# Plane stores split by head, one table request moved to ScalarE, one split of maxima moved to VectorE

### What does this kernel compute?

```python
qkv = layernorm(x) @ w_qkv + b_qkv                     # 16 heads of 8 columns
scores = einsum('bhtd,bhsd->bhts', q, k) / sqrt(8)
scores = scores + rpe_bias(T)[None]                    # a function of t - s, one table per head
attn = softmax(scores); out = einsum('bhts,bhsd->bhtd', attn, v)
x = x + out @ w_out + b_out
g = sigmoid(top2(xn @ router_w.T)); g = g / sum(g)     # xn = layernorm(x); 8 experts, 2 per token
x = x + sum_e g_e * ((silu(xn @ w_gate[e]) * (xn @ w_up[e])) @ w_down[e])
```

### Which lines change?

The store of all 128 plane rows becomes two: rows 16 to 31 (heads 2 and 3) first, with a semaphore of their own, rows 32 to 127 after; rows 0 to 15 are no longer stored. SyncE loads head 2's rows after the first store, and waits for the later rows at the turn in which it loads head 4's. ScalarE issues the request for head 2's table, after the first half of its early work on the tables; the second half of head 1's `etab` moves from ahead of the first step to step 3 of head 0. The split of head 15's maxima moves from POOL to VectorE, right behind the last `take_max`.

```diff
-        planes_stored = sem("planes_stored")
+        first_stored, planes_stored = sem("first_stored"), sem("planes_stored")
...
+        FIRST_ROWS, LATER_ROWS = slice(2 * DH, 4 * DH), slice(4 * DH, HEADS * DH)
...
                 for n in range(PLANES):
                     sp.wait_ge(plane_ready[QS][n], 1)
-                sp.dma_start(q_planes, qp[:, :, :]).then_inc(planes_stored, 16)
+                sp.dma_start(q_planes[FIRST_ROWS, :, :], qp[FIRST_ROWS, :, :]).then_inc(first_stored, 16)
                 for i in KEYS:
                     for n in range(PLANES):
                         sp.wait_ge(plane_ready[i][n], 1)
-                sp.dma_start(k_planes, kp[:, :, :]).then_inc(planes_stored, 16)
-                sp.wait_ge(planes_stored, 2 * 16)
+                sp.dma_start(k_planes[FIRST_ROWS, :, :], kp[FIRST_ROWS, :, :]).then_inc(first_stored, 16)
+                sp.dma_start(q_planes[LATER_ROWS, :, :], qp[LATER_ROWS, :, :]).then_inc(planes_stored, 16)
+                sp.dma_start(k_planes[LATER_ROWS, :, :], kp[LATER_ROWS, :, :]).then_inc(planes_stored, 16)
+                sp.wait_ge(first_stored, 2 * 16)
                 load_head(sp, 2)
                 for h in range(HEADS):
-                    if h + 2 < HEADS:
+                    if 1 <= h < HEADS - 2:
                         sp.wait_ge(max_done, (h + 1) * QT)
                         sp.wait_ge(etab_made, 2 * (h + 1))
                         load_tab(sp, h + 2)
                     if h + 3 < HEADS:
+                        if h == 1:
+                            sp.wait_ge(planes_stored, 2 * 16)
                         if h >= 1:
                             sp.wait_ge(exp_scores, h * KC)
                         load_head(sp, h + 3)
...
-                    if k == SPLIT_AT and u + 1 < HEADS:
+                    if k == SPLIT_AT and u + 1 < HEADS - 1:
                         split_maxima(u + 1)
...
                 for part in range(2):
                     make_etab(0, part)
+                act.wait_ge(max_done, QT)
+                act.wait_ge(etab_made, 2)
+                load_tab(act, 2)
                 make_etab(1, 0)
-                make_etab(1, 1)
                 copy_shift(0)
...
-                    if k == EXP_AT[1] and 1 <= u < HEADS - 1:
+                    if k == EXP_AT[1] and u + 1 < HEADS:
                         make_etab(u + 1, 1)
...
+                def split_last_maxima():
+                    dve.wait_ge(max_done, MAX_STEPS)
+                    dve.wait_ge(shift_in_ps, HEADS - 1)
+                    last_max = row_max[(HEADS - 1) % 2]
+                    nc.vector.tensor_copy(shifts[:, :, 0], last_max[:, :]).then_inc(shifts_high, 1)
+                    dve.wait_ge(shifts_high, HEADS)
+                    nc.vector.tensor_tensor(shifts[:, :, 1], last_max[:, :], shifts[:, :, 0], ALU.subtract)\
+                      .then_inc(shifts_ready, 1)
...
                     for a in max_steps_at(g):
                         take_max(a)
+                        if a == MAX_STEPS - 1:
+                            split_last_maxima()
```

### What does the profiler show before the change?

The page is one execution under the profiler, slowest core; times in us unless marked ns, Lnnn a source line. Parts: engine busy times, 40 slices in busy tenths (PEclk is TensorE's granted clock), DMA queues, the critical chain, the costliest instruction groups (busy, mean ns, idle before and its releaser), DMA issues.

```text
span 209.4 us, 4965 instructions; the slowest of 8 cores (202.6 to 209.4 us)
## 1 busy us (share of the span) xinstructions
PE 186.5 (89%) x1802; PEld 115.2 (55%) x1802; DVE 174.0 (83%) x371; ACT 129.9 (62%) x239; POOL 135.9 (65%) x156
## 2 busy tenths in 40 slices
PE   6587982999999999999999999999679999999993
PEld 6354541754444444535435344443348888888883
DVE  6986894669999999699999899898475667888885
ACT  2146483299698797998998998998385123223220
POOL 8644017269989999899999999999805281900000
PEclk9999999599999999999999999999699999999999
DMA  5507917417739849948754763600000000000001
GB/s 132 138 19 187 283 42 185 166 24 218 205 107 291 238 94 214 296 138 276 197 121 154 162 141 114 212 3 0 3 0 3 0 3 0 0 0 2 3 0 50
DMA packets 8258, 23.15 MB, mean 111 GB/s; under 512 B 1034, under 2 KB 2618, under 8 KB 8234
## 3 DMA queue, kind: packets, MB, share of 16 engines
q1 hardware_dynamic: 8090, 22.60, 39.3%
q10 hardware_dynamic: 144, 0.23, 0.5%
HBM read 21.29 MB, written 1.54 MB: 109 GB/s over the span
## 4 chain that ended last, share of the span: by engine, by line
PE 38%; POOL 15%; ACT 14%; DMA 13%; issue 10%; DVE 7%; SPq 1%; ACTq 0%; POOLq 0%; DVEq 0%
POOL prob L436 12%; ACT prob L558 8%; PE ps L1072 6%; DMA tables<-bias_rows 4%; PE ps L866 4%; PE ps L927 4%; PE ps L947 4%; DMA k_planes<-kp 4%; PE ps L1059 3%; PE ps L1061 3%; PE ps L1060 3%; ACT tables L530 3%; DMA kst<-k_planes 3%; PE ps L909 3%; DMA xk<-x_keys 3%
## 5 line engine op out<-in xcount | busy, mean ns | idle before, releaser
L436 POOL TENSOR_TENSOR prob<-prob,tables 128x512 f32<-128x512 f32 x68 | 100.2, 1499 | 12.6 <-ACT prob L558 12.1
L686 DVE CUSTOM_DVE_ANT_0 ps<-ps,tables 128x1024 f32<-128x1024 f32 x64 | 77.5, 1236 | 11.7 <-DMA tables<-bias_rows 5.9
L558 ACT ACTIVATE prob<-ps 128x512 f32<-128x512 f32 x128 | 73.2, 601 | 18.1 <-PE ps L927 9.3
L927 PE MATMUL ps<-qst,kst 98*128 98x512 bf16 x128 | 50.2, 396 | 4.5 <-ACT prob L558 2.2
L712 DVE TENSOR_TENSOR prob<-prob,tables 128x512 f32<-128x512 f32 x53 | 43.6, 830 | 4.7 <-ACT prob L558 4.7
L909 PE MATMUL ps<-kst,qst 72*128 72x512 bf16 x128 | 38.9, 387 | 3.6 <-DMA kst<-k_planes 3.6
L947 PE MATMUL ps<-prob,vall 128*32 128x128 f32 x1024 | 35.4, 280 | 0.0
L947 PEld LDWEIGHTS ps<-prob,vall 128*32 128x32 f32 x1024 | 26.6, 111 | 11.6 <-POOL prob L436 5.3
L927 PEld LDWEIGHTS ps<-qst,kst 98*128 98x128 bf16 x128 | 12.2, 97 | 34.2 <-ACT prob L558 21.7
L582 ACT ACTIVATE prob<-ps 128x512 f32<-128x512 f32 x16 | 9.6, 598 | 25.7 <-PE ps L1061 24.0
L530 ACT ACTIVATE tables<-tables 128x704 f32<-128x704 f32 x32 | 24.7, 781 | 0.0
(11 more groups left out here) (133 smaller groups left out, 196.2 us busy)
## 6 DMA issues: line engine op xcount, KB each, us to landing
tables<-bias_rows SPq DMA_DIRECT2D x16, 704.0 KB, 6.1
kst<-k_planes SPq DMA_DIRECT2D x14, 144.0 KB
rest<-bias_rows SPq DMA_DIRECT2D x7, 256.0 KB, 5.2
w_raw<-w_gate SPq DMA_DIRECT2D x2, 512.0 KB, 5.9
w_raw<-w_up SPq DMA_DIRECT2D x2, 512.0 KB, 7.6
w_raw<-w_down SPq DMA_DIRECT2D x2, 512.0 KB, 7.1
qst<-q_planes SPq DMA_DIRECT2D x42, 24.0 KB
k_planes<-kp SPq DMA_DIRECT2D x1, 768.0 KB, 7.8
```

The costliest lines, as they stand in the source:

```text
L436: pool.tensor_tensor(prob[g % PROBS][:, :], prob[g % PROBS][:, :], etab[u % ETABS][:, k * P:k * P + QUERIES], ALU.mult).then_inc(pool_mult ...
L558: nc.scalar.activation(prob[g % PROBS][:, :], exp_ps[turn_of(g) % 2], ACT.Exp).then_inc(exp_done, 1)
L686: nc.vector.tensor_tensor_reduce(out=max_ps[a % 2], in0=max_ps[a % 2], in1=tab[u % 2][:, q * P:q * P + SEQ], scale=1.0, scalar=-3.0e38, op ...
L927: last = nc.tensor.matmul(exp_ps[turn_of(g) % 2], kst[u % 4][0:KROWS, k * P:(k + 1) * P], qst[u % 4][0:KROWS, :], start=True, stop=by(g) ! ...
```

### How long did it take before?

| what | value |
|---|---|
| median of 3 runs | 209.03 us (208.87 to 210.15) |
| the profiled execution's own time | 211.16 us |
| its span, slowest core (core 3) | 209.4 us |
| spans of the other cores | 202.6 to 206.7 us |
| busy share: PE, DVE, ACT, POOL | 89%, 83%, 62%, 65% |
| chain that ended last: PE, POOL, ACT, DMA, issue, DVE | 38%, 15%, 14%, 13%, 10%, 7% |

### What was expected?

On the slowest core, late rows and table of head 2 leave all engines dry, and POOL's split lies on the chain before head 15's exponentials. 2.2 + 1.4 = 3.6 us; 209.0 - 3.6 = 205.4 us, range 203.0 to 208.0.

### What happened to the run time?

Change in run time: -1.2%.

The changed kernel took 207.28 us (median of 15 runs, 205.28 to 209.05) against 210.44 us for the kernel before in the same session (15 runs, 208.79 to 213.91). The ratio is 0.9876, with a 95% interval of 0.9845 to 0.9908: some 2.6 us less (210.44 x 0.0124). In a second session it was 0.9827 (0.9769 to 0.9886). In some executions the cores of a die ran at a lower clock and took longer; ratios and mean spans leave these out.

The account below looks back on a forecast made before the run.

Parts of the forecast that it names:

- the early part: Before head 2: its table requested at about 28.1 instead of 31.62 us and its rows issued earlier; counted as 2.2 us.
- the split: Before head 15's exponentials: VectorE does the split off POOL's queue, where two instructions took 0.60 and 0.66 us; 1.4 us less.
- should reach the end: From head 2 on: later heads follow in a fixed rhythm, so a shift at head 2 carries through; 2.2 us counted.
- the table sets the gain: At head 2: rows, issued some 5 us earlier, land before the table, which lands at 34.4, 3.5 us earlier on core 3.
- The strongest way to the other side: At head 2: shared DMA engines and extra ScalarE work make the start 2.5 us later, 211.5 us; slower by over 1%: 0.06.

Follow-up runs that it names:

- the early part alone: The changed kernel with the last head's split of maxima put back on POOL: 209.44 us against 210.63 for the kernel before, ratio 0.9923.

### Why was the prediction right in its direction, and wrong in its two terms?

The main cause of the gain is the last head's split on VectorE. Moved alone, it gave a ratio of 0.9847 in one session and 0.9859 in another (3.2 and 3.0 us), as much as the whole change within what the time of the slowest core can tell (0.9876 and 0.9827). On the mean of the eight cores' spans it is 2.1 us of the 3.1 us that the whole change gained. The forecast of 205.4 us, against 207.28 measured with a ratio that stands for 2.6 us, had 3.6 us as a sum of 2.2 from the early part and 1.4 from the split. That the sum came near is luck: one term was too large and the other too small.

**The split, sized at 1.4 us, was worth more.** The step counted POOL's two splitting instructions, 0.60 and 0.66 us with a gap. On the three cores whose clock held there in the profile before, the stretch from the last maximum to the transposes of the outputs went from 12.5 or 12.6 us to 11.5, which is 1.0 to 1.1 us, a little under the estimate. But TensorE waited 1.63 us for the split, and on the other five cores its granted clock then fell to 1.2 GHz in the middle of the last head; there the stretch had been 13.7 to 14.9 us, so that 2.2 to 3.4 us were won. The mean of the eight cores is 2.1 us (13.6 to 11.5). In all six profiles with the split on VectorE, 48 cores, the stretch is 11.5 us; in two profiles with it on POOL the clock fell there on 8 of 16 cores, so the wait does not always bring the fall. The time is that of the slowest core, and the core that was last in the profile before was one of the five. What the prediction missed could have been read on its page: the line of the clock has a dip to 0.6 in the slice from 147 to 152 us.

**The early part, sized at 2.2 us, brought less.** On the mean of the eight cores' spans it was worth 0.8 us alone and 1.0 us on top of the split (standard errors 0.4 and 0.3). In the time, which the slowest core sets, its ratios stand for 1.6 us alone and 0.7 us on top of the split, the latter within the noise. Its mechanism was seen: on the slowest core after the change the table was asked for at 28.15 us and landed 6.0 us later, where the sum had 6.3. But the 2.2 us was a choice between 3.5 us on the slowest core before and less than 1 us on a quick one, and already at head 2 the mean lead was only 1.1 us. Two steps failed as well.

The first is that a shift at head 2 "should reach the end". In three profiles with the early part and whole weights (two of the whole change, one of the early part alone) the mean lead over three without it (the kernel before and two of the split alone) was 1.1 us at head 2, 1.0 at head 5 and 0.25 at the last maximum, where two profiles of one kernel differ by 0.8 to 1.0 us. The loss lies in heads 6 to 8, where the weights load beside the tables: there the tables were in flight for 8.0 us on average and up to 11.4, against 7.1 and at most 9.6 without the early part. From head 5 to head 9 an undisturbed core takes 30.1 us; 9 of 24 cores with the early part took 0.9 to 5.2 us longer, and none of 24 without it took over 0.7 us longer. With seven eighths of the weight traffic left out the tables took 5 us, none of 16 cores was late there, the lead stayed at 1.4 us to the end, and the early part was worth 2.2 us of time on top of the split (0.977 against 0.9875). That shows that the late tables of heads 6 to 8 come from the weight traffic. How much of the gain it takes back is less sure: on the mean core 0.6 us (1.6 against 1.0), with a standard error of 0.4. All nine late cores were in the two profiles of the whole change and none in the profile of the early part alone, although these kernels differ only behind the last maximum. Why the collision is worse when the cores come earlier is not shown; that they come closer together in time would fit.

The second is that head 2's rows would land before its table, so that "the table sets the gain". On most cores they did. On the cores where the stores run long they did not: in these three profiles with the early part, TensorE waited 2.1 to 4.1 us for the k rows of head 2 on 4 of 24 cores, and two of these four were the slowest of their run. On one of these two the rows were asked for at 28.5 us, only 2.3 us earlier than on the slowest core before, and were in flight for 8.4 us instead of 5.5. The prediction had named the later stores as sharing the queue and then gave them no price. That the later stores are what delays the rows was not tried, for instance by holding them back.

Such a wait also has a price that the sum left out. On the slowest core before, TensorE had waited 3.63 us for these rows, and its granted clock was then 0.50 (1.2 GHz) from 36.4 to 42.0 us: from head 2 to head 5 it took 25.5 us, against 23.2 to 23.3 on the cores of that profile that had waited under 1 us. This dip, too, is on the page before, as 0.5 in the slice from 36.6 to 41.9 us. With the early part such waits were rarer (4 of 24 cores against 9 of 24, too few to be sure) but no cheaper where they stayed.

The Trainium skill, "DMA: Bandwidth & Descriptors", section "Issuing engines are not separate DMA queues", says that transfers started by different engines run on the same 16 DMA engines and interleave, so that another issuing engine saves only issue time. The trace agrees: asked for by ScalarE, head 2's table took 5.3 to 7.4 us on the eight cores after the change, and 6.0 to 6.8 us asked for by SyncE before it; the request came earlier, the transfer was not quicker.

The strongest way to the other side, a start that is 2.5 us later because all transfers meet at once, did not come about on the whole: head 2 began 0.8 us earlier on the mean of the cores. On the slowest core of one profile of the whole change it began 14.9 us after that core's first maximum, as late as on the slowest core before (14.7), but there the k rows and not the table were late. One point stays open: the early part alone measured 0.9923 (1.6 us), more than the 0.5 us that its profile leads the kernel before by at the last maximum. In that profile the clock fell at the end on three cores instead of five; whether the early part has to do with that is not known.

### What carries over to other kernels?

A lead won early is worth what is left of it behind the next stretch whose limit is something else: look in the windows for one where the DMA share is near 1, and follow the lead head by head. A short wait of TensorE near the end may cost more than its length: read the clock's line behind it before sizing the term. Where the slowest of eight cores sets the time, size a change by what it does to the cores that can be last, not to one of them; and to tell parts apart, compare the mean span of all cores, which here scattered less than the slowest one.

### What did the runs show of the hardware?

The split was not short on VectorE. Its cast of 128x4 elements took 1.21 us beside a POOL multiplication, and the subtraction right after it 0.17 us; on POOL the two took 0.65 and 0.65 us beside VectorE's multiplications, and 0.19 and 0.20 us at the first head, when VectorE ran no multiplication. The Trainium skill, "SBUF — State Buffer", section "SBUF: two separate sides", says that VectorE, in a two-port mode or with two inputs from SBUF, and GpSimd share a pair of ports that one of them holds for a whole instruction while the other is blocked. These durations agree with it, though no run here was made to test it. The gain came from the place in the order, not from the faster engine.

A higher DMA share did not mean more bytes: in the windows from 60 to 75 us, 0.95 went with 190 GB/s on core 2 after the change, and in the second profile of the split alone, also core 2, 0.76 with 215 GB/s:

```profile
60.00:75.00 15.00, 14.32 (x174) 6.85 (x172) 14.67 (x27) 13.04 (x25) 14.14 (x14) 1.00 0.76 215
```
